# Projections in halves, layer norm on ScalarE and denominators on GpSimd in a fused attention and expert kernel

### What does this kernel compute?

```python
def attention(x):                    # x: the normalized input, H = 16, D = 32
    q, k, v = (heads(x @ W.T + b) for W, b in ((Wq, bq), (Wk, bk), (Wv, bv)))
    mask = (j >= i - 128) & (j < i + 128)
    scores = where(mask, q @ k.T, 0.0) * D ** -0.5     # outside the band a score is 0, not -inf
    return merge(softmax(scores) @ v)

def experts(x):                      # E = 32, C = ceil(1.25 * 8192 / 32) = 320
    probs = softmax(x @ w_router)
    top1, gate = argmax(probs), max(probs)
    pos = place of the token among those of its expert
    y = down[top1](silu(gate_w[top1](x)) * up[top1](x))
    return x + where(pos < C, y * gate, 0.0)

xn = layernorm(x)                    # over the 512 columns, eps 1e-5, no scale or offset
out = x + attention(xn) + experts(xn)
```

### What does the change do?

The twelve products of a projection are issued in two halves of six, and tables say which halves are issued between a step's scores and its turning (`BETWEEN`), which later in the step (`AFTER`), and which at the end of step 7 for the round after next (`FIRST`). ScalarE's bias passes, GpSimd's splits, the moves of q and k and the doubling of their rows (now in halves) follow these places, the value projections' store and fetch come one step later. The two x tiles are both turned at the end of step 6, the second into `p_misc`. Layer norm's pass over x is an activation with a scale and an offset on ScalarE in steps 4 and 5, with the offset made by two more small operations on GpSimd. The product and sum that make the softmax denominators are done on GpSimd in steps 3 and 7; VectorE keeps the reciprocal. The router's turning and `logits` go from step 1 to step 2, and `choose` from step 2 to step 3. The diff leaves out renumbered semaphore waits and the start before the first round.

```diff
+        NEWTON = 14
         R_LO, R_LOGIT, R_MAX, R_NTOP, R_IDX, R_TOPF, R_HOT, R_SEEN, R_POS, R_REJ, R_SLOTF, R_SLOT, R_GATE = (
             1, 2, 3, 5, 6, 8, 9, 11, 13, 15, 16, 17, 18)
         N_CONST = 25
+        def x_bank(tt):
+            return p_misc[:] if tt >= 2 * TPQ and tt % TPQ else p_proj[:, tt % TPQ, :]
         turn_banks = [p_turn[:, 0, :], p_turn[:, 1, :], p_score[:, 0, :], p_score[:, 1, :]]
...
         def tg(v):
             return v.rearrange("p t g -> p (t g)")
+        SPLITS = ((0,), (1, 2), (3,), (4, 5), (6, 7), (), (), ())
+        FIRST = (0, 1)
+        BETWEEN = ((2,), (3, 4), (7, 8), (9, 10), (13, 14, 15), (), (), ())
+        AFTER = ((), (5, 6), (), (11, 12), (), (), (), ())
...
                 q, j = divmod(tt, TPQ)
                 w.wait_ge(s_xn, tt + 1)
-                w.wait_ge(s_vadd, TPQ * (q - 1) + j + 1)
+                if q < 2 or j == 0:
+                    w.wait_ge(s_vadd, TPQ * (q - 1) + j + 1)
+                else:
+                    w.wait_ge(s_add, 2 * (q - 2) + 1)
                 for k in range(KT):
-                    m = e.transpose(p_proj[:, j, k * P:(k + 1) * P], xn[:, j, k * P:(k + 1) * P], ident[:])
+                    m = e.transpose(x_bank(tt)[:, k * P:(k + 1) * P], xn[:, j, k * P:(k + 1) * P], ident[:])
                 m.then_inc(s_xturn, 1)
-            def project(q, which, f):
+            def project(q, which, f, half):
                 r = f % 2
...
                 if n % (2 * KT) >= 2:
                     w.wait_ge(s_pout, n - 1)
-                for i in range(3 * KT):
+                else:
+                    w.wait_ge(s_vadd, TPQ * q)
+                for i in range(6 * half, 6 * half + 6):
                     k, (a, b) = i // 3, TERMS[i % 3]
                     m = e.matmul(p_proj[:, r, 0:QT], wt[:, which, a, k, f * P:(f + 1) * P], xt[:, b, k, :],
                                  start=i == 0, stop=i == 3 * KT - 1)
-                m.then_inc(s_proj, 1)
-            def project_v(q, t):
+                if half:
+                    m.then_inc(s_proj, 1)
+            def project_v(q, t, half):
                 w.wait_ge(s_whi, 3 * KT)
                 w.wait_ge(s_wlo, 3 * KT)
                 w.wait_ge(s_pout, 2 * KT * (q + 1) - 1 + t)
-                for i in range(3 * KT):
+                for i in range(6 * half, 6 * half + 6):
                     k, (a, b) = i // 3, TERMS[i % 3]
                     m = e.matmul(p_proj[:, t, :], xt[:, a, k, t * P:(t + 1) * P], wt[:, 2, b, k, :],
                                  start=i == 0, stop=i == 3 * KT - 1)
-                m.then_inc(s_projv, 1)
+                if half:
+                    m.then_inc(s_projv, 1)
...
                 w.wait_ge(s_att, h + 1)
                 w.wait_ge(s_fare, h + 1)
-                if T >= 4:
-                    w.wait_ge(s_route, ROUTE * min(q + 2, NQ - 1) + R_LOGIT)
                 for t in range(4):
                     m = e.transpose(p_misc[:, t * P:(t + 1) * P], attT[:, t * P:(t + 1) * P], ident[:])
                 m.then_inc(s_fin, 1)
-            def chunk(q, T, n):
+            def piece(q, n):
+                project(q, n // (2 * KT), n // 2 % KT, n % 2)
+            def between(q, T):
                 if q + 1 >= NQ:
                     return
-                if T < 3:
-                    project(q + 1, T // 2, 2 * (T % 2) + n)
-                elif T in (3, 4) and n == 0:
-                    project(q + 1, 1, T - 1)
-                elif T in (5, 6) and n == 0:
-                    project_v(q + 1, T - 5)
+                for n in BETWEEN[T]:
+                    piece(q + 1, n)
+                if T in (5, 6):
+                    project_v(q + 1, T - 5, 0)
+            def after(q, T):
+                if q + 1 < NQ:
+                    for n in AFTER[T]:
+                        piece(q + 1, n)
+                    if T in (5, 6):
+                        project_v(q + 1, T - 5, 1)
             def step(s):
                 q, T = divmod(s, NT)
                 ahead, more = q + 1 < NQ, s + 1 < NS
-                if T == 7 and q + 2 < NQ:
-                    turn_x((q + 2) * TPQ)
                 if more:
                     scores(s + 1, 0)
                     scores(s + 1, 1)
-                chunk(q, T, 0)
-                chunk(q, T, 1)
-                if T == 7 and q + 2 < NQ:
-                    turn_x((q + 2) * TPQ + 1)
+                between(q, T)
                 if T == 0 and ahead:
                     router_products(q + 1)
-                if T == 1 and ahead:
+                if T == 2 and ahead:
                     route_turn(q + 1)
...
                     far_sums(q)
                 turn_probs(s, 2)
+                if T == 6 and q + 2 < NQ:
+                    turn_x((q + 2) * TPQ)
+                    turn_x((q + 2) * TPQ + 1)
+                if T == 7 and q + 2 < NQ:
+                    for n in FIRST:
+                        piece(q + 2, n)
...
                     w.wait_ge(s_projv, TPQ * q)
                     w.wait_ge(s_logit, q)
-                e.activation(xt[:, 0, :, j * P:(j + 1) * P], p_proj[:, j, :].rearrange("p (k t) -> p k t", k=KT),
+                e.activation(xt[:, 0, :, j * P:(j + 1) * P], x_bank(tt).rearrange("p (k t) -> p k t", k=KT),
                              ACT.Copy).then_inc(s_xhi, 1)
+            def layer_norm(tt):
+                q, j = divmod(tt, TPQ)
+                w.wait_ge(s_newton, NEWTON * (q + 1))
+                if q:
+                    w.wait_ge(s_xturn, tt - TPQ + 1)
+                    w.wait_ge(s_xnst[j], 16 * q)
+                    w.wait_ge(s_resadd, tt - TPQ + 1)
+                e.activation(xn[:, j, :], res[:, tt % XR, :], ACT.Identity, bias=shift[:, j:j + 1],
+                             scale=rstd[:, j:j + 1]).then_inc(s_xn, 1)
...
                 if T == 7 and q + 2 < NQ:
                     x_hi((q + 2) * TPQ)
+                    x_hi((q + 2) * TPQ + 1)
+                if T == 0 and ahead:
+                    stage_out(q + 1, 0, 0)
+                    logits_out(q + 1)
+                if T == 1 and ahead:
+                    stage_out(q + 1, 0, 1)
                 if T == 2 and ahead:
+                    stage_out(q + 1, 0, 3)
+                if T == 3 and ahead:
+                    stage_out(q + 1, 1, 0)
                     router_exp(q + 1)
-                if T < 4 and ahead:
-                    stage_out(q + 1, T // 2, 2 * (T % 2))
-                if T == 4 and ahead:
-                    stage_out(q + 1, 1, 3)
-                if T == 0 and ahead:
-                    logits_out(q + 1)
                 if T == 3 and q < NQ:
                     far_rows_out(q)
-                if T == 7 and q + 2 < NQ:
-                    x_hi((q + 2) * TPQ + 1)
-                if T < 3 and ahead:
-                    stage_out(q + 1, T // 2, 2 * (T % 2) + 1)
+                if T == 4 and ahead:
+                    stage_out(q + 1, 1, 2)
+                    stage_out(q + 1, 1, 3)
                 turned(s, 0)
                 if more:
                     exps(s + 1, 0)
                     exps(s + 1, 1)
+                if T in (1, 3) and ahead:
+                    stage_out(q + 1, T // 2, 2 if T == 1 else 1)
                 if T == 0 and q > 0 or T == 4:
                     att_out(s - 1)
                 turned(s, 2)
+                if T in (4, 5) and q + 2 < NQ:
+                    layer_norm((q + 2) * TPQ + T - 4)
...
-            def layer_norm(tt):
-                q, j = divmod(tt, TPQ)
-                w.wait_ge(s_newton, 12 * (q + 1))
-                if q:
-                    w.wait_ge(s_xturn, tt - TPQ + 1)
-                    w.wait_ge(s_xnst[j], 16 * q)
-                    w.wait_ge(s_resadd, tt - TPQ + 1)
-                e.tensor_scalar(xn[:, j, :], res[:, tt % XR, :], moments[:, j, 0:1], rstd[:, j:j + 1], ALU.subtract,
...
                 w.wait_ge(s_norm, 4 * h)
                 e.tensor_tensor(cols(far_e[:]), cols(p_misc[:]), wide(eo), ALU.mult).then_inc(s_fare, 1)
-                e.tensor_tensor(tg(den[:, par, four, :]), tg(n_out[:, four, :]), eo, ALU.mult).then_inc(s_den, 1)
-                w.wait_ge(s_den, 3 * h + 1)
-                e.tensor_tensor(tg(den[:, par, four, :]), tg(den[:, par, four, :]), tg(row_sum[:, par, four, :]),
-                                ALU.add).then_inc(s_den, 1)
-                w.wait_ge(s_den, 3 * h + 2)
+                w.wait_ge(s_dsum, 2 * h + 2)
                 e.reciprocal(tg(rden[:, par, four, :]), tg(den[:, par, four, :])).then_inc(s_den, 1)
...
                 q, T = divmod(s, NT)
                 ahead, more = q + 1 < NQ, s + 1 < NS
+                if T == 6 and ahead:
+                    v_add(q + 1, 0)
                 if more:
...
                 if T == 7 and q + 2 < NQ:
                     x_lo((q + 2) * TPQ)
+                    x_lo((q + 2) * TPQ + 1)
+                if T == 3 and ahead:
+                    choose(q + 1)
```

(111 more changed lines are left out.)

1 line of the change is left out of this document (removed).

### What does the profiler show before the change?

How to read it: one execution, slowest core, us unless ns; L and a number is a source line. 1 busy time by engine, 2 the same in 40 slices (tenths; PEclk the granted TensorE clock), 3 DMA queues, 4 the chain that set the end, 5 groups by cost and what they waited for, 6 DMA issues and landing times.

```text
span 2385.9 us, 57873 instructions
## 1 busy us (share of the span) xinstructions
PE 2251.9 (94%) x21300; PEld 1995.9 (84%) x21300; DVE 1714.2 (72%) x4311; ACT 1498.3 (63%) x4302; POOL 1440.9 (60%) x1821
## 2 busy tenths in 40 slices
PE   5999999999999999999999999979999999999999
PEld 5888788888888888878888888858989898989897
DVE  4788788887888878888888888875555555555553
ACT  2777777777777777777777777764444444444443
POOL 5456655665565665665566566527766666666663
PEclk8999999999999999999999999989999999999999
DMA  6455655655565655565565566456656565656561
GB/s 163 114 129 123 179 125 131 162 146 124 151 162 120 150 155 127 122 181 127 131 167 146 118 160 155 111 156 209 228 188 210 183 216 184 214 180 212 181 216 57
DMA packets 349915, 376.46 MB, mean 158 GB/s; under 512 B 169663, under 2 KB 235327, under 8 KB 347585
## 3 DMA queue, kind: packets, MB, share of 16 engines
q1 hardware_dynamic: 327616, 322.52, 50.1%
q0 software_dynamic: 22016, 50.24, 6.3%
HBM read 196.50 MB, written 88.23 MB: 119 GB/s over the span
## 4 chain that ended last, share of the span: by engine, by line
PE 57%; DVE 21%; SPq 8%; issue 6%; DMA 4%; ACT 2%; POOL 1%; DVEq 0%; POOLq 0%; ACTq 0%
DVE prob L915 10%; PE p_score L529 9%; PE p_turn L529 9%; PE p_proj L293 8%; PE p_proj L551 8%; SPq L1356 7%; PE p_turn L382 5%; PE p_att L551 4%; PE p_proj L303 4%; PE p_att L403 3%; PE p_score L368 3%; DVE den L937 2%; PE p_misc L502 2%; DVE xn L813 2%; DMA q_land<-stage 2%
## 5 line engine op out<-in xcount | busy, mean ns | idle before, releaser
L915 DVE CUSTOM_DVE_ANT_0 prob<-p_score,mask 128x384 f32<-128x384 f32 x768 | 576.0, 828 | 139.6 <-PE p_score L368 136.9
L648 ACT ACTIVATE prob<-prob,neg_max 128x384 f32<-128x384 f32 (+1 forms) x1024 | 595.1, 582 | 16.6
L382 PE MATMUL p_turn<-ident,prob 128*128 128x128 f32 x2816 | 433.3, 278 | 12.0 <-ACT prob L648 7.5
L293 PE MATMUL p_proj<-xt,wt 128*128 128x256 f32 x3072 | 393.3, 282 | 9.7 <-DVE xt L833 7.6
L368 PE MATMUL p_score<-ks,qn 96*128 96x384 f32 (+1 forms) x1024 | 342.4, 391 | 63.3 <-DVE row_max L915 55.4
L293 PEld LDWEIGHTS p_proj<-xt,wt 128*128 128x128 f32 x3072 | 383.8, 191 | 17.1 <-issue 17.1
L382 PEld LDWEIGHTS p_turn<-ident,prob 128*128 128x128 f32 x2816 | 331.5, 142 | 44.4 <-ACT prob L648 9.7
L662 ACT ACTIVATE probT<-p_turn 128x512 f32<-128x512 f32 x448 | 261.9, 585 | 139.3 <-PE p_turn L382 139.0
L1185 POOL CAST stage<-stage 128x256 fp32r<-128x256 f32 x256 | 101.6, 397 | 340.2 <-ACT stage L617 339.6
L368 PEld LDWEIGHTS p_score<-ks,qn 96*128 96x128 f32 x1024 | 170.0, 192 | 126.0 <-DVE row_max L915 114.1
L1198 POOL CAST qn<-q_land 96x1024 fp32r<-96x1024 f32 x128 | 257.4, 2019 | 0.0
(11 more groups left out here) (135 smaller groups left out, 4081.4 us busy)
## 6 DMA issues: line engine op xcount, KB each, us to landing
q_land<-stage SPq DMA_DIRECT2D x512, 64.0 KB, 2.0
ks<-stage SPq DMA_DIRECT2D x512, 64.0 KB
wraw<-in_L_ffn_w_gate SPq DMA_DIRECT2D x32, 1024.0 KB, 5.6
wraw<-in_L_ffn_w_up SPq DMA_DIRECT2D x32, 1024.0 KB, 6.7
wraw<-in_L_ffn_w_down SPq DMA_DIRECT2D x32, 1024.0 KB, 5.2
res<-in_L_attn_x SPq DMA_DIRECT2D x64, 256.0 KB, 3.3
sum_rows<-res SPq DMA_DIRECT2D x64, 256.0 KB, 3.0
xn_rows<-xn SPq DMA_DIRECT2D x64, 256.0 KB, 3.0
```

Source lines behind the costliest of these rows:

```text
L293: m = e.matmul(p_proj[:, r, 0:QT], wt[:, which, a, k, f * P:(f + 1) * P], xt[:, b, k, :], start=i == 0, stop=i == 3 * KT - 1)
L382: m = e.transpose(p_turn[:, n % 2, g * P:(g + 1) * P], prob[:, (s * QH + g) % SR, jj * P:(jj + 1) * P], ident[:])
L648: a = e.activation(prob[:, slot, 0:wd], prob[:, slot, 0:wd], ACT.Exp, bias=neg_max[:, par, T, g:g + 1], scale=SCALE, accum_out=row_sum[:, ...
L915: e.tensor_tensor_reduce(prob[:, slot, 0:CH * wd].rearrange("p (t c) -> p c t", c=CH), p_score[:, g % 2, 0:CH * wd].rearrange("p (c t) -> ...
```

### How fast was the old version?

| | |
|---|---|
| time, median of 3 runs | 2390.03 us (2387.34 to 2390.39) |
| profiled execution: its time, its span | 2387.74 us, 2385.9 us |
| TensorE busy | 2251.9 us, 94% of the span |
| VectorE busy | 1714.2 us, 72% |
| ScalarE busy | 1498.3 us, 63% |
| GpSimd busy | 1440.9 us, 60% |
| granted TensorE clock, mean | 0.984 of full speed |
| masked pass on VectorE, 128x384 | 768 times, 828 ns each |
| exponentials on ScalarE | 1024 times, 582 ns each |

### What was expected?

The prediction took attention to be bound by TensorE's work and what it waits for, with at most 91.5 us to win. Its terms, 42 + 20 - 51, gave a gain of about 10 us: 2380 us, range 2340 to 2425 us.

### What happened to the run time?

The edit cost 3.2% of the run time.

The changed kernel takes 2465.28 us (four runs, 2462.92 to 2469.47) against 2389.72 us for the kernel before: a ratio of 1.032 with a 95% interval of 1.0302 to 1.0338, slower by 75.6 us. The forecast was 2380 us with a range up to 2425 us.

What follows compares the result with a forecast made beforehand.

Steps and rivals of the forecast that it cites:

- score products would stop waiting for VectorE's masked passes: Attention steps 5 and 6: waits behind VectorE's denominator product and layer norm go, about 1.4 us a round, 42 over 30.
- a new wait in step 7 for VectorE's value bias addition: Step 7: next projection's first halves wait behind VectorE's queue, 2.1 us idle against 0.4, costing 51 us over 30 rounds.
- Half products spread over odd steps hide a little more, some 20 us: Attention's odd steps: half products of the projections placed there hide a little more waiting, a gain of some 20 us.
- the sum: Attention: 42 us of masked waits plus 20 of hiding, less 51 of step 7 wait, a gain of about 10 us.
- the way to a slower kernel: Step 7 wait in full, and steps 2 and 4 halves wait for ScalarE's bias pass, some 1 us more a round: about 2415 us.
- the waits around steps 3 and 4 stay about as they were: Steps 3 and 4: routing choice moves to step 3, step 2 keeps its statistics, so waits there stay about unchanged.
- The change leaves TensorE's work as it is: Attention: TensorE, busy for 1408.5 of 1500 us, keeps its work; the change only moves waits.

Runs made afterwards that it cites:

- the three waits away: The changed kernel with first halves back in step 0, step 3's halves regrouped and the residual's loads behind the key rows' doubling: 2375.62 us, ratio 0.9940.

### Why was the prediction wrong?

**What the change cost.** The main cause of the slowdown is the new order of the projections and of the turning of x on TensorE, with the passes and transfers that follow it, not the work that moved between engines. With layer norm on ScalarE and the denominators on GpSimd alone, the kernel took 2352.8 us, 36 us faster than before; the whole change took 2465.3, so the order costs 112.5 us. It does so through three waits that the order before had not or hardly had, and through stretches in which the granted clock was at its lower level (0.50, 1.2 GHz). Over 30 attention rounds TensorE waited 53.5 us for the value bias addition in step 7, 35.7 us for ScalarE's bias pass in step 4 and 31.3 us for the doubled key rows (5.1 before), while the masked waits fell from 50.9 to 7.2 us; and it ran at half clock for some 107 us instead of 17, at a mean granted clock of 0.96 instead of 0.99. Undoing the first halves in step 7, regrouping the halves of step 3, taking 256 KB loads from ahead of the doubling (they had stood there in the kernel before too), and turning x in step 7 again brought it to 2355.2 us, level with the moves alone.

**The forecast that score products would stop waiting for VectorE's masked passes, a gain of about 42 us: right.** These waits fell by 43.7 us over 30 rounds, and the moves alone, which left 13.3 us of them, gained 36 us in time. VectorE's denominator product, 875 ns on average and 1.74 us at its longest in the rows read, took 222 ns on GpSimd. Layer norm's pass took 1147 ns on average on VectorE and 806 ns on ScalarE.

**The forecast of a new wait in step 7 for VectorE's value bias addition, 2.1 us a round against 0.4 before, 51 us in all: right in kind and size.** It was 1.88 us in an ordinary round, 53.5 us over 30, and VectorE's queue had the order that was written down, two x subtractions, two masked passes, the bias addition. But it isn't worth its length: with the two halves put back in step 0 the wait was 3.3 us, and the kernel only 22 us faster (2443.0 us), as 20 us came back as waits for masked passes and TensorE's busy time rose by 10.8 us, though its granted clock was no lower.

**"Half products spread over odd steps hide a little more, some 20 us": wrong, and the step that failed most.** The other, smaller waits did fall, by 16.4 us, but the same halves made a larger wait, for the pass in which ScalarE adds the projection's bias and empties the bank. The forecast named it, some 1 us a round behind ScalarE's exponentials, and left it out of the sum, as the way to a slower kernel. It was some 1.2 us in every round, 35.7 us in all. The second half of the second key slice stands later in step 3, so its bias pass stands behind four exponentials on ScalarE; TensorE has only two score products and one half ahead of the next use of that bank. With that half and its bias pass ahead of the exponentials the wait was 0.3 us and the kernel took 2410.6 us, 54.7 us less: the largest single effect, since it also brought the last key slice forward and took 11.7 us from the wait for key rows. This wait is also what refutes "the waits around steps 3 and 4 stay about as they were": it stands in step 4.

**The key rows had no term in the sum: the second thing it lacked.** TensorE's wait for them in step 7 rose from 5.1 to 31.3 us, up to 3.3 us at a time, mostly in two rounds of every four. Two parts of it are shown. With the two moves alone it was 13.2 us: a TensorE that waits less for masked passes comes to the key rows sooner. And 256 KB loads of the residual go ahead of the doubling in the queue: with the loads behind it the changed kernel waited 10.8 us and took 2449.3 us.

**The clock had no term at all.** Before, 25 of 30 rounds ran at a mean granted clock of 1.00; after, 11 did. TensorE's busy time for the same products rose by 14.4 us only (1366.9 to 1381.3), because at a clock of 1.00 a round held less of it than before, 44.7 against 45.4 us; the half clock itself was some 31 to 36 us dearer, an estimate from the time that TensorE was busy at either level (some 17 us at half clock before, 89 after). "The change leaves TensorE's work as it is" was right of the products and wrong of their time. Turning both x tiles in step 6 instead of step 7 had no price either. With the three waits away the kernel took 2375.6 us, and with the tiles turned in step 7 again 2355.2, though an ordinary round idled as long, 1.4 us: the round was 1.7 us shorter because the clock stayed at 1.00 instead of averaging 0.96. This is shown for the kernel without the three waits; in the changed kernel itself the turning was not put back alone. The Trainium skill's page "TensorE: Matmul & The Clock Gate", Part 1, has the clock set by TensorE's recent activity; these rounds agree, 0.56 and 0.59 right behind a step 7 without the turning and 1.00 with it.

**The sum, as measured over 30 rounds**: 43.7 us of masked waits and 16.4 us of smaller ones (sums of v 7.8 to 4.8, x subtraction 5.4, turning 8.0) gone; 53.5 + 35.7 + 26.2 us of new ones; 3.4 us of gaps too short for the list of waits; 14.4 us of busy time, which is the half clock less the shorter rounds at full clock. That is the 73.1 us by which the rounds grew.

What stays open is when exactly the clock falls. The changed kernel's 11 rounds at a clock of 1.00 idled 1.88 us in step 7; with step 3 regrouped the wait was the same 1.88 us and every ordinary round ran at 0.96; with the three waits away the longest idle stretch of an ordinary round was 0.8 us, and 23 of 30 rounds ran at 0.96 or lower. The thinnest two microseconds of step 7 held 1.20 us of TensorE's work where the clock then fell and 1.07 where it did not. Neither the wait's length nor that window decides it, and no run here tells what does.

### What carries over to other kernels?

When work is taken off an engine that others wait for, look at what the freed engine will reach sooner and list every wait it will meet there, transfers among them; here the next one was a transfer that had been just in time. When an accumulation is cut into pieces, the piece that completes a bank must stand where its reader is free, not behind that reader's longest run of work: one regrouping was worth 54.7 us. Do not read the clock's cost from busy time alone: here it rose by 14.4 us while the half clock cost more than twice that, by the estimate above. And make each part of such a change by itself: the two moves alone were 36 us faster, and they would have been thrown away with a schedule that cost 112.5.

### What did the runs show that was not expected?

- The same idle time costs differently. Two ordinary rounds with 1.4 us idle took 47.6 and 45.9 us, by whether the turning of x stood in the thin step (windows at a clock of 0.56 and 0.59 against 1.00).
- Taking a wait of 53.5 us away gave 22 us, and taking one of 35.7 us away gave 54.7 us. The size of a wait in the list says little about what its removal brings when the waits follow one another round a loop.
- A gain can come with more half clock. Regrouping step 3 gave the largest gain, 54.7 us, while the time at half clock rose from some 107 to 137 us.
- A VectorE product of 128x16 took 1.74 us in one place and 0.18 us in another of the kernel before, 875 ns on average; the same product on GpSimd took 222 ns. In two rounds read beside GpSimd, the long product's end fell together with that of a 2 us cast there (1012.45 + 1.99 = 1014.44 against 1012.75 + 1.74 = 1014.49); the short one began while GpSimd was idle:

```profile
1012.45 1.99 POOL L1198 CAST qn<-q_land 96x1024 fp32r<-96x1024 f32 x1
...
1036.60 0.18 DVE L937 TENSOR_TENSOR den<-n_out,e_out 128x16 f32<-128x16 f32 x1
1036.70 0.40 POOL L1185 CAST stage<-stage 128x256 fp32r<-128x256 f32 x1 [1.00 <-ACT stage L617]
```

The Trainium skill, "GPSIMD Engine Reference", section 1, says that GpSimd's interfaces to SBUF are shared with VectorE and that VectorE instructions with two inputs in SBUF contend for them; this product has two, and these rows agree, though no run here stilled GpSimd to show it.
